# Four dummy products between the first scores and the wait for the decay rows

**Profiler page.** One profiled execution on the slowest core, in us unless ns is written; L12 is line 12 of the kernel. 1 busy time (PEld: TensorE's weight loads), 2 busy tenths in 40 slices (PEclk: granted clock), 3 DMA queues, 4 the chain that ended last, 5 costly groups with the idle time before them and its releaser, 6 DMA issues. The chain is left out here.

```text
span 308.7 us, 5545 instructions; the slowest of 8 cores (304.0 to 308.7 us)
## 1 busy us (share of the span) xinstructions
PE 229.9 (74%) x1968; PEld 172.1 (56%) x1968; DVE 222.8 (72%) x542; ACT 166.4 (54%) x335; POOL 111.8 (36%) x152
## 2 busy tenths in 40 slices
PE   0098996739999999600476625789999669999996
PEld 0098996427777677400222102528799537888875
DVE  5289977886697978888379996874571664877782
ACT  1107886014565787662499737744554126856740
POOL 9784005040074865470766410056920000012211
PEclk9999999978999999965579975895899776999999
DMA  2898973120000000000539824300000000700001
GB/s 66 237 244 137 144 237 109 38 68 3 2 0 2 2 0 4 0 0 0 86 92 346 150 38 64 55 2 2 2 2 2 4 1 0 276 2 0 1 0 34
DMA packets 36119, 18.94 MB, mean 61 GB/s; under 512 B 24532, under 2 KB 32572, under 8 KB 35788
## 3 DMA queue, kind: packets, MB, share of 16 engines
q1 hardware_dynamic: 35804, 18.60, 25.8%
q10 hardware_dynamic: 288, 0.00, 0.0%
HBM read 17.73 MB, written 0.87 MB: 60 GB/s over the span
## 5 line engine op out<-in xcount | busy, mean ns | idle before, releaser
L602 PE MATMUL banks<-q_masked,k_pad 128*128 128x256 f32 x128 | 39.0, 433 | 0.0
L1557 POOL TENSOR_TENSOR KT<-KT,stage_xt 128x512 f32<-128x512 f32 x6 | 7.8, 1293 | 69.7 <-DVE stage_xt L1586 69.7
L706 ACT ACTIVATE decay<-banks 128x512 f32<-128x512 f32 x32 | 19.0, 597 | 25.1 <-PE banks L609 24.8
L422 DVE TENSOR_TENSOR c_t<-banks,decay 128x512 f32<-128x512 f32 x32 | 21.9, 689 | 9.5 <-ACT decay L706 8.0
L254 POOL TENSOR_TENSOR values<-C,value_mean 64x1024 f32<-64x1024 f32 x8 | 15.5, 1937 | 31.7 <-DVE value_mean L327 31.1
L1635 ACT ACTIVATE W_raw<-banks,b_cols 128x512 f32<-128x512 f32 x32 | 21.1, 684 | 10.5 <-PE banks L1657 9.5
L602 PEld LDWEIGHTS banks<-q_masked,k_pad 128*128 128x128 f32 x128 | 24.1, 207 | 4.0 <-issue 0.3
L619 PEld LDWEIGHTS banks<-values,c_t 128*64 128x64 f32 x512 | 17.9, 140 | 13.9 <-DVE c_t L422 9.6
L573 PE MATMUL banks<-gate_w,C 128*128 128x16 f32 x64 | 14.3, 372 | 15.0 <-DMA C<-in_ctx_t_dram 15.0
L84 DVE BATCH_NORM_STATS2 row_stats<-X 128x6 f32<-128x128 f32 x72 | 15.3, 278 | 10.1 <-DMA X<-in_x_dram 7.3
L573 PEld LDWEIGHTS banks<-gate_w,C 128*128 128x128 f32 x64 | 14.2, 332 | 15.0 <-issue 15.0
(11 more groups left out here) (336 smaller groups left out, 624.2 us busy)
## 6 DMA issues: line engine op xcount, KB each, us to landing
X<-in_x_dram SPq DMA_DIRECT2D x4, 512.0 KB, 10.7
C<-in_ctx_t_dram SPq DMA_DIRECT2D x4, 512.0 KB, 11.2
k_pad<-in_ctx_t_dram SPq DMA_DIRECT2D x4, 512.0 KB, 10.7
C<-in_ctx_v_dram SPq DMA_DIRECT2D x4, 512.0 KB, 7.1
W_raw<-in_W_dram SPq DMA_DIRECT2D x1, 2048.0 KB, 11.6
C<-weight_dram SPq DMA_DIRECT2D x2, 1024.0 KB, 5.7
pos_right<-pos_dram SPq DMA_DIRECT2D x12, 64.0 KB
CT<-in_ctx_t_dram SPq DMA_DIRECT2D x1, 256.0 KB, 3.6
```

The lines of the kernel that those rows point to most:

```text
L422: dve.tensor_tensor(m.c_t[z][:, :], banks[n % SCORE_BANKS], m.decay[n % len(m.decay)][:, :], ALU.mult).then_inc(sm.weighed, 1)
L602: ins = pe.matmul(banks[n % SCORE_BANKS].rearrange("p (k c s) -> p k c s", k=MASKS, c=2)[:, :, c, :], m.k_pad[:, 2 * n + c].rearrange("p r ...
L706: act.activation(m.decay[n % len(m.decay)][:, :], banks[4 + n % 2], ACT.Exp).then_inc(sm.exped, 1)
```

**Timings so far.**

| what | value |
|---|---|
| time, median of 3 runs | 309.76 us (309.44 to 310.06) |
| profiled execution, its own time | 310.66 us |
| its span, slowest core (7) | 308.7 us |
| spans of the 8 cores | 304.0 to 308.7 us |
| mean granted TensorE clock, core 7 | 0.889 |
| TensorE busy, core 7 | 229.9 us (74%) |
| VectorE busy, core 7 | 222.8 us (72%) |
| ScalarE busy, core 7 | 166.4 us (54%) |

**Computes.**

```python
log_f = jax.nn.log_sigmoid(fg)                 # gates: [q, k, v] @ gate weights
cs = jnp.cumsum(log_f, axis=-1)
log_D = where(tril, cs[..., :, None] - cs[..., None, :], -inf) + ig[..., None, :]
max_log_D = jnp.max(log_D, axis=-1, keepdims=True)
D = jnp.exp(log_D - max_log_D)
qk = jnp.einsum('bhsd,bhtd->bhst', qh, kh) / sqrt(dh)
C = qk * D
normalizer = maximum(abs(C.sum(-1)), exp(-max_log_D))
h = jnp.einsum('bhst,bhtd->bhsd', C / (normalizer + EPS), vh)
x = x + jnp.tanh(g_xattn[0]) * (layernorm(h) * out_w)
```

**Change tried.** Four f32 products of the identity (stationary) with 512 columns of `q_masked` (moving) are put between the scores of the first two tiles and the waits for `row_max` and `rows_in`. They write bank 5, which the decay exponent of the second tile overwrites later; nobody reads them. In the profile an f32 product shows as two matmul instructions.

```diff
+LOOP_WARM = 4
 ...
             for n in range(AHEAD):
                 scores(n)
+            for _ in range(LOOP_WARM):
+                pe.matmul(banks[5], m.ident[:, :], m.q_masked[:, 0, 0:512], start=True, stop=True)
             pe.wait_ge(sm.row_max, 1)
             pe.wait_ge(sm.rows_in, 32)
             for n in range(AHEAD):
                 decay(n)
```

**Predicted.** The prediction took TensorE as the engine that ends last, with VectorE bounding the gain at the loop's start. Of 2.1 us saved there nearly all reaches the end: 309.76 - 2.0 = 307.8 us, range 306.8 to 309.4.

**Outcome.** The kernel needs nearly the same time, 0.28% less.

The kernel with the four dummy products took 309.53 us (median of 19 runs) against 310.11 us for the kernel before in the same session; the ratio is 0.9972, with a 95% interval of 0.9958 to 0.9985. So it is faster by 0.9 us (0.4 to 1.3), not by the 2.0 us forecast, and its median lies just above the range of 306.8 to 309.4 us. Part of that last miss is the session's: the forecast started from 309.76 us, and the kernel before took 310.11 us here.

The account below looks back on a forecast made before the run.

Parts of the forecast that it names:

- TensorE waits, and the loop then starts slowly: Before the decay rows land: TensorE idles 4.71 us on core 7, then takes 6.1 us to the second tile's values.
- Of eight dummy instructions one would be slow and seven fast, ending just when the rows land: In the gap: 0.9 us slow or 0.5 us fast each, clock rising near 63 us, end at about 66.3 us.
- The forecast's 0.24 us for a fast score instruction: Late in the loop: a 256-column score instruction takes 0.24 us, against 0.45 us at the start; used to size the dummies.
- The loop then starts at full clock, bounded by VectorE: Loop's start: full clock; VectorE's second product ends at 70.51 us, so the second tile's values start about 70.5 us.
- the way to a miss that the prediction named: In the gap: clock rises only after the dummies, which take 7.2 us and end at 69.05 us; time 312.3 us.
- 2.1 us saved: Loop's start: the second tile's values start about 70.5 instead of 72.63 us.
- Nearly all of it reaches the end: After the loop's start: TensorE work fills the loop and what follows waits for it, so 2.0 us comes off the time.
- The slowest core gains as the others do: Whole kernel, not stated: the saving read on core 7, the slowest, was taken off the kernel's time of 309.76 us.

**Why the prediction was wrong.**

The main cause of the measured gain is TensorE's clock at the start of the tile loop. With four dummies the first stretch of the loop, from the first decay product to the second tile's values, took 4.06 us on average over 24 cores instead of 5.61. With one dummy, too short to last until the decay rows landed, it stayed at 5.68 us and the time did not move (ratio 1.0005); with six it was 3.81 us on all eight cores, and the time was 307.3 us (ratio 0.9950, 0.9929 to 0.9971, which overlaps that of four, 0.9951 to 0.9996). The forecast missed in the size of the saving: it counted 2.1 us at the loop's start and passed nearly all of it on to the time, where the loop's start saved 1.55 us and the time 0.9 us.

- **TensorE waits, and the loop then starts slowly.** Right. Without dummies it sat idle for 4.3 to 6.3 us, and the first group of four score instructions in the loop took 1.91 us instead of 1.03.
- **Of eight dummy instructions one would be slow and seven fast, ending just when the rows land.** Right in kind: 4.4 us forecast (0.9 and seven times 0.5), 4.64 us measured on the slowest core of the first trace. But on 12 of 24 cores the clock rose earlier than forecast, while the scores still ran (3.00 to 3.49 us instead of 3.62), and the dummies took 3.60 us. On five of these twelve they ended 2.0 to 2.4 us too early. The forecast's 0.24 us for a fast score instruction does not come out of its row late in the loop, which gives 0.28 (1.13 us for four); a fast dummy instruction took 0.45 us against the 0.5 estimated, so little hangs on it.
- **The loop then starts at full clock, bounded by VectorE.** Right on 19 of 24 cores: 3.80 us measured, 3.96 forecast (70.51 less 66.55 us), with the values starting 0.05 us after VectorE's second product. On the other five, those with the longest gap left, the clock fell again within about 1 us of the work's return, and it was 5.03 us. This partial failure was not foreseen: the way to a miss that the prediction named was dummies that end too late.
- **2.1 us saved.** This is the step that failed: the term was mis-sized. It was read from one core of one execution, the slowest, whose loop started in 6.08 us; the mean of 24 cores was 5.61 us, with values from 4.84 to 6.35. From that mean the forecast's own working gives 1.65 us (5.61 less 3.96). With the five early falls counted, the loop's start saved 1.55 us on the mean core.
- **Nearly all of it reaches the end.** The rest of the loop kept it: 74.1 us on every core of every kernel. The mean core's span shortened by 1.2 us (305.46 to 304.27, standard errors 0.10 and 0.12), so some 0.3 us is missing, which is within two standard errors (0.2 us for the difference of the two savings). What follows the loop took 161.8 and 162.0 us on average in two traces before and 162.2 us in the changed kernel's second trace, so it explains at most a part of this; whether there is a real remainder stays open. Six dummies leave a like remainder: 1.4 us by the loop and its overrun, 0.7 us in the mean core; that difference (standard error 0.2) is clear of the noise, and its cause is open.
- **The slowest core gains as the others do.** This step was taken without being said, and the runs leave it open. The time is set by the slowest of eight cores. With four dummies the slowest core gained 0.9 us (standard error 0.3) and the mean core 1.2 us (0.2), too close to tell apart. The distance between the two went from 1.6 to 1.9 us; with six of eight experts left out of both kernels it went the other way, from 2.3 to 2.1 us. With six dummies, which act on all cores alike, it went from 1.8 (0.1) to 1.2 us (0.2), and the slowest core gained 1.2 us with only 0.7 us on the mean. That uneven starts of the loop widen the distance would fit this, and is not shown. Much of what makes a core the slowest seems to lie ahead of the dummies: in five of the six traces with all eight experts it is the core whose first scores began last (at 56.2 to 58.2 us). In the second trace of the changed kernel the slowest core, 306.7 us, had a fast loop start (3.80 us); its first scores began at 57.85 us and those of the others at 54.5 to 55.7 us.

A first theory of the miss was that TensorE gives the time back at 0.81 of its clock in the last stage. The runs do not bear it out. The first trace of the changed kernel had such stretches on six cores, costing 0.8 to 1.9 us; its second had none, and the ratio was the same (0.9972 and 0.9973). With six of eight experts left out of both kernels the mean core was 1.2 us shorter (0.3) with the dummies, as with all of them. Traces cover one execution of each set, so this is not settled. In the session with the stretches the changed kernel's mean granted clock over its timed runs was 0.884, with a mean core of 305.8 us, against 0.890 and 304.3 us in the next session; but the kernel before was slower there too (310.11 against 308.92 us), which would fit stretches that strike both kernels alike.

The Trainium skill, "TensorE: Matmul & The Clock Gate", section "What's actually happening", says that the array runs at half clock by default and again after idle time, and that activity releases it. By that rule the one dummy, with 3.0 to 4.5 us of idle time behind it, should do nothing and the six should keep the clock, and these runs agree (5.68 and 3.81 us for the loop's start). The same section says that the point at which the clock changes differs from run to run; the traces agree, with the scores taking 3.62 us in one core and 3.03 us in another of the same kernel.

**What to carry to other kernels.**

A burst of dummy products ahead of a wait pays only if it lasts until the wait ends, or nearly so (gaps up to 1.8 us did no harm here, gaps from 2.0 us did); size it by the latest end of the wait and the earliest rise of the clock seen on any core, and accept some overrun (0.4 us here) rather than a gap. Read a cost that varies with the clock from all cores of several traces, not from the slowest core of one: the core read here started its loop in 6.08 us where the mean was 5.61, and what made it the slowest was mostly something else, first scores that began at 58.2 us where the other seven had 54.5 to 55.7. When a kernel's time is that of the slowest core, compare the slowest core and the mean core apart: they can gain differently (1.2 and 0.7 us with six dummies).

**What the runs showed of the hardware.**

- The granted clock of the profile does not always show the half clock. On one core of the kernel before, its column reads 1.00 for all of 62 to 68 us, while four score instructions of the loop take 1.91 us, as long as on cores where it reads 0.50; durations are the safer sign. These are its stretches, and a line of its TensorE timeline:

```profile
62.00:66.00 4.00, 2.25 (x6) 1.61 (x7) 2.93 (x4) 1.08 (x2) 1.92 (x1) 1.00 0.10 17
66.00:68.00 2.00, 2.00 (x22) 1.16 (x20) 1.90 (x5) 1.04 (x3) 0.00 (x0) 1.00 0.00 0
```

```profile
64.56 1.91 PE L602 MATMUL banks<-q_masked,k_pad 128*128 128x256 f32 x4
```

- Between its two levels TensorE ran at 0.81 for 7 to 16 us in dense f32r products, on cores 2 and 3 of one die and on all four of the other, while cores 0 and 1 stayed at 1.00. The Trainium skill, "TensorE: Matmul & The Clock Gate", section "Seeing it yourself", tells of a peak-current limit that takes a whole die to 13/16 (0.8125) of the clock when three of its cores run dense products. The level agrees; that it takes the whole die does not hold on the first die here, where only two of four cores show it. The same stage ran in five other traces with all eight experts, of other launches, without it.
- With four dummies, gaps of 2.0 to 2.4 us between the last dummy and the first decay product (5 of 24 cores) were followed by a stretch at half clock, at a price of 1.2 us (5.03 less 3.80); gaps of 0.5 to 1.8 us (19 cores) were not. The clock did not fall in the gap but just after it: on the core whose decay products began at 63.27 us after 2.25 us of idle time it was 1.00 over 62 to 63 us, 0.84 over 63 to 64 us and 0.50 over 64 to 65 us.
